# The mixer's stages in another order on four engines, with mixing in two halves

## The edit

Each engine's list of stages gets another order and other lags. `mix`, `join`, `conv_first` and the taps are cut so that halves can be listed apart, and the statistics of the layer norm (`moments`) are listed apart from `residual`. One product of the decay's cross block is written as a `tensor_tensor` with a broadcast column in place of a `tensor_scalar` with two scalars. More steps are unrolled ahead of the loop (`peel`), and none is kept back for after it. The arithmetic is the same.

```diff
-            run_steps(sp, n_seq, [(store, 4), (load_x, 1), (load_xT_ahead, 0), (load_following, 0), (blank_rows, 0)],
+            run_steps(sp, n_seq, [(store, 4), (load_xT_ahead, 0), (load_x, 2), (load_following, 0), (blank_rows, 0)],
...
-            def mix(b):
-
-                pe.wait_ge(s_xt, b.count(1, 1))
-                pe.wait_ge(s_mt, b.count(NB, NB))
-                if b.known() and b.value() == n_seq - 1:
-                    pe.wait_ge(s_y, b.ago(1).count(2, 2))
-                else:
-                    pe.wait_ge(s_bcc, b.ago(-1).count(1, 1))
-                    pe.wait_ge(s_v, b.ago(-1).count(1, 1))
...
+            def mix(half):
+                def run(b):
+                    if half == 0:
+                        pe.wait_ge(s_xt, b.count(1, 1))
+                        pe.wait_ge(s_mt, b.count(NB, NB))
+                    if b.known() and b.value() == n_seq - 1:
+                        pe.wait_ge(s_y, b.ago(1).count(2, half + 1))
+                    elif half == 0:
+                        pe.wait_ge(s_bcc, b.ago(-1).count(1, 1))
+                    else:
+                        pe.wait_ge(s_v, b.ago(-1).count(1, 1))
+                    for m in (2 * half, 2 * half + 1):
...
             run_steps(pe, n_seq, [
-                (in_x(0), 0), (scores, 1), (decay(0), 1), (in_x(1), 0), (decay(1), 1), (in_bc, 0), (step_size, 0),
-                (decay(2), 1), (out(0), 2), (turn_x, 1), (out(1), 2), (squares_sum, 2), (in_z, 0), (cumulate, 0),
-                (mix, 1)], spare=2)
+                (in_bc, 1), (decay(2), 2), (in_x(1), 1), (out(0), 3), (turn_x, 2), (squares_sum, 3), (out(1), 3),
+                (cumulate, 1), (in_z, 1), (mix(0), 2), (scores, 1), (mix(1), 2), (decay(0), 1), (in_x(0), 0),
+                (decay(1), 1), (step_size, 0)], peel=6)
...
             run_steps(act, n_seq, [
-                (exp_decay(0), 1), (y_high, 2), (exp_decay(1), 1), (conv_first, 0), (exp_decay(2), 1), (softplus, 0),
-                (normalise, 3), (squares, 2), (take_bc, 0), (take_x, 1), (x_high_next, 0), (take_sums, 2),
-                (keys_high, 1), (silu_z, 0), (cum_high, 0), (silu_conv, 0)], spare=2)
+                (conv_first(1), 2), (take_x, 3), (take_sums, 4), (take_bc, 2), (cum_high, 2), (normalise, 5), (silu_z, 2),
+                (x_high_later, 0), (silu_conv, 2), (exp_decay(0), 2), (y_high, 3), (exp_decay(1), 2), (squares, 3),
+                (softplus, 1), (exp_decay(2), 2), (conv_first(0), 1), (keys_high, 2)], peel=8)
...
-                dve.tensor_scalar(to_s[32:64, 1, :], cum[32:64, P:2 * P].bitcast(F32), to_s_sel[32:64, 0:1], -1.0,
-                                  ALU.mult, ALU.mult).then_inc(s_to_s, 1)
...
+                dve.tensor_tensor(to_s[32:64, 1, :], cum[32:64, P:2 * P].bitcast(F32),
+                                  to_s_sel[32:64, NT:NT + 1].to_broadcast([32, P]), ALU.mult).then_inc(s_to_s, 1)
...
             run_steps(dve, n_seq, [
-                (join, 2), (residual, 3), (mask_g, 1), (weigh(0), 1), (negate, 3), (weigh(1), 1), (taps(0), 0),
-                (weigh(2), 1), (bias_dt, 0), (taps(1), 0), (log_decay, 0), (taps(2), 0), (cum_parts, 0), (prep_once, 0),
-                (keys_low, 2)], spare=2)
+                (residual, 3), (weigh(0), 1), (bias_dt, 0), (moments, 3), (weigh(1), 1), (negate, 3), (weigh(2), 1),
+                (log_decay, 0), (taps(0, 0, 1, 2, 3), 0), (taps(1, 0, 1, 2, 3), 0), (cum_parts, 0),
+                (taps(2, 0, 1, 2, 3), 0), (join(0), 1), (mask_g, 0), (join(1), 1), (prep_once, 0), (keys_low, 1)], peel=6)
...
             run_steps(pool, n_seq, [
-                (skip, 1), (y_low, 2), (inv_std, 3), (add_squares, 2), (x_low_next, 0), (inv_rms, 2), (spread_cum, 0)],
-                spare=2)
+                (spread_cum, 1), (x_low_later, 0), (y_low, 2), (inv_std, 3), (add_squares, 2), (skip, 1), (inv_rms, 2)],
+                peel=6)
```

More of the change, by code:

```diff
@@ L187, in mixer_phase @@
         to_t_sel = sb("to_t_sel", [ROWS, H])
-        to_s_sel = sb("to_s_sel", [ROWS, NT])
+        to_s_sel = sb("to_s_sel", [ROWS, NT + 1])
         e_x = sb("e_x", [P, NB, H, P])
@@ L417, in turn_x @@
                 last.then_inc(s_T, 1)
-            def mix(b):
-                pe.wait_ge(s_xt, b.count(1, 1))
-                pe.wait_ge(s_mt, b.count(NB, NB))
-                if b.known() and b.value() == n_seq - 1:
-                    pe.wait_ge(s_y, b.ago(1).count(2, 2))
-                else:
-                    pe.wait_ge(s_bcc, b.ago(-1).count(1, 1))
-                    pe.wait_ge(s_v, b.ago(-1).count(1, 1))
[L428 to L437, removed]
+            def mix(half):
[10 more added lines that the diff above has]
+                    for m in (2 * half, 2 * half + 1):
+                        for c in range(NT):
+                            for a in range(2):
+                                h = 2 * m + a
+                                last = pe.matmul(ps_y[HD * a:HD * a + HD, m, P * c:L], x_t[:, c, HD * h:HD * h + HD],
+                                                 mt[:, h, 2 * P * c:2 * P + P * c], start=(c == 0), stop=(c == NT - 1))
+                    last.then_inc(s_Y, 1)
+                return run
             def out(c):
@@ L478, in _, with conv_first, run @@
             act.activation(a_neg[:, :], a_neg[:, :], ACT.Exp).then_inc(s_whi_a, 1)
[L480 to L488, removed]
+            def conv_first(half):
+                def run(b):
+                    if half == 0 and not b.before(1):
+                        act.wait_ge(s_sx, b.ago(1).count(1, 1))
+                    act.wait_ge(s_xc, b.count(2, half + 1))
+                    for m in (2 * half, 2 * half + 1):
+                        act.activation(conv[:, m, :], ps_xc[:, m, :], ACT.Identity,
+                                       bias=cb[:, m:m + 1], scale=cw[:, m, D_CONV - 1:D_CONV]).then_inc(s_tap, 1)
+                return run
             def exp_decay(j):
@@ L545, in x_high, with x_high_later @@
                 act.activation(xT_hi[:, b.par, :, :], xT_f[:, b.par, :, :], ACT.Copy).then_inc(s_xhi, 1)
-            def x_high_next(b):
-                if not (b.known() and b.value() + 1 >= n_seq):
-                    x_high(b.ago(-1))
+            def x_high_later(b):
+                if not b.before(1):
+                    x_high(b)
             def take_sums(b):
@@ L606, in prep_out, with taps @@
                                   ).then_inc(s_wout, 1)
-            def taps(i):
+            def taps(i, *ms):
                 def run(b):
-                    for m in range(MI):
+                    for m in ms:
                         if i == 0:
@@ L645, in run @@
                     dve.wait_ge(s_gm, b.count(1, 1))
-                    if not b.before(1) and j == 0:
-                        dve.wait_ge(s_Y, b.ago(1).count(2, 2))
+                    if j == 0:
+                        if b.before(1):
+                            dve.wait_ge(s_wout, MI + 2)
+                        else:
+                            dve.wait_ge(s_Y, b.ago(1).count(2, 2))
                     dve.scalar_tensor_tensor(out=mt[:, :, P * j:P * j + P], in0=e_x[:, j, :, :], scalar=1.0,
@@ L667, in cum_parts @@
                 if b.before(1):
-                    dve.wait_ge(s_sel, 12)
+                    dve.wait_ge(s_sel, 13)
                 else:
@@ L679, in cum_parts, with join, run @@
                                   cum[32:64, 0:P].bitcast(F32).unsqueeze(1).to_broadcast([32, NT, P]),
-                                  to_s_sel[32:64, :].unsqueeze(2).to_broadcast([32, NT, P]), ALU.mult)
-                dve.tensor_scalar(to_s[32:64, 1, :], cum[32:64, P:2 * P].bitcast(F32), to_s_sel[32:64, 0:1], -1.0,
-                                  ALU.mult, ALU.mult).then_inc(s_to_s, 1)
-            def join(b):
-                dve.wait_ge(s_xd, b.count(1, 1))
-                for half in range(2):
-                    dve.wait_ge(s_Y, b.count(2, half + 1))
[L689 to L696, removed]
+                                  to_s_sel[32:64, 0:NT].unsqueeze(2).to_broadcast([32, NT, P]), ALU.mult)
+                dve.tensor_tensor(to_s[32:64, 1, :], cum[32:64, P:2 * P].bitcast(F32),
+                                  to_s_sel[32:64, NT:NT + 1].to_broadcast([32, P]), ALU.mult).then_inc(s_to_s, 1)
+            def join(half):
+                def run(b):
+                    at = slice(2 * half, 2 * half + 2)
+                    if half == 0:
+                        dve.wait_ge(s_xd, b.count(1, 1))
+                    dve.wait_ge(s_Y, b.count(2, half + 1))
+                    dve.tensor_tensor(ps_y[:, at], ps_y[:, at], xd[:, at], ALU.add).then_inc(s_t1, 1)
+                    if half == 0:
+                        dve.wait_ge(s_zs, b.count(1, 1))
+                        if not b.before(2):
+                            dve.wait_ge(s_yhi, b.ago(2).count(1, 1))
+                            dve.wait_ge(s_ylo, b.ago(2).count(1, 1))
```

(20 more changed lines are left out.)

## The computation

```python
def mixer(x):                                   # 32 x 256 x 256
    z, xc, Bm, Cm, dtm = split(x @ in_proj_w.T) # 512, 512, 8, 64, 64 columns
    dt = softplus(Bm + dt_bias)
    xc = silu(depthwise_causal_conv(xc, conv_w, conv_b))   # 4 taps
    a_bar = exp(dt * -exp(A_log))               # decay of each head and token
    # scan over tokens, 8 heads of 64: h = a*h + b x^T;  y = h c
    y = scan(a_bar, Cm, dtm, xh=xc.reshape(..., 8, 64))
    y = (y + xh * D_param) * silu(z)
    y = y / sqrt(mean(y * y) + 1e-6) * norm_w
    return y @ out_proj_w.T
x = layernorm(x + mixer(x))
# cross attention and experts follow
```

## Where the time went without the edit

| | before |
|---|---|
| median of 3 runs | 2448.85 us (2448.59 to 2463.16) |
| profiled execution | 2449.33 us, span 2447.3 us |
| busy, whole span | PE 87%, DVE 68%, ACT 57%, POOL 45% |
| items of the mixer from 200 to 800 us | 22 |
| TensorE's granted clock there | 0.86 to 0.88 of full speed |

### One profiled run, no edit

One profiled execution on the slowest core, in us unless ns is written; L12 is line 12 of the kernel. 1 busy time (PEld: TensorE's weight loads), 2 busy tenths in 40 slices (PEclk: granted clock), 3 DMA queues, 4 the chain that ended last, 5 costly groups with the idle time before them and its releaser, 6 DMA issues. The chain is left out here.

```text
span 2447.3 us, 53349 instructions
## 1 busy us (share of the span) xinstructions
PE 2131.4 (87%) x15868; PEld 1917.9 (78%) x15869; DVE 1668.8 (68%) x4452; ACT 1386.3 (57%) x2937; POOL 1092.1 (45%) x1344
## 2 busy tenths in 40 slices
PE   6777777777776769899999999999996999999968
PEld 6766677667766768788888888888885999999944
DVE  7566556655666543366677677677675799999966
ACT  5555555555555553376666666666663555555525
POOL 2443434443444320114344344343343577777767
PEclk9888888888888789999999999999998999999965
DMA  7333323333333015422222222222221877777648
GB/s 270 116 109 139 117 104 107 134 123 104 104 130 130 22 70 203 163 66 83 89 72 73 77 69 77 77 69 75 72 72 63 270 253 259 258 259 260 225 151 288
DMA packets 178777, 330.47 MB, mean 135 GB/s; under 512 B 26300, under 2 KB 52932, under 8 KB 178692
## 3 DMA queue, kind: packets, MB, share of 16 engines
q1 hardware_dynamic: 165732, 293.75, 36.3%
q0 software_dynamic: 12960, 35.67, 3.9%
HBM read 176.20 MB, written 153.15 MB: 135 GB/s over the span
## 5 line engine op out<-in xcount | busy, mean ns | idle before, releaser
L1586 ACT ACTIVATE b_wk_f<-b_ps_s,b_nmx 128x77 f32<-128x77 f32 x1024 | 233.7, 347 | 16.6 <-DVE b_nmx L1632 16.6
L1594 ACT ACTIVATE b_pT<-b_ps_pT 77x1024 f32<-77x1024 f32 x128 | 130.7, 1021 | 142.3 <-PE b_ps_pT L1490 142.3
L2053 ACT ACTIVATE c_hid<-c_ps_h,c_b_c 128x256 f32<-128x256 f32 x284 | 111.3, 475 | 162.9 <-PE c_ps_h L116 162.8
L2183 POOL DMA_INDIRECT made_scratch<-c_o_s,c_to x142 | 160.0, 1127 | 91.2 <-issue 46.0
L672 DVE SCALAR_TENSOR_TENSOR a_cum<-a_p,a_of_part,a_cum_hi 64x256 fp32r<-64x256 f32 x32 | 15.2, 476 | 266.1 <-ACT a_cum_hi L570 266.1
L1857 POOL DMA_INDIRECT sent_scratch<-b_x_t,b_pos x128 | 128.1, 1001 | 141.7 <-DVE b_x_t L1728 101.9
L461 PE MATMUL a_p<-a_one_col,a_s_all 128*128 128x1 f32 x128 | 31.5, 350 | 174.1 <-POOL a_s_all L815 174.1
L1648 DVE TENSOR_TENSOR k_wk_lo<-b_ps_oT,k_wk_lo 128x512 fp32r<-128x512 f32 x128 | 88.0, 687 | 130.5 <-ACT k_wk_lo L1600 130.5
L461 PEld LDWEIGHTS a_p<-a_one_col,a_s_all 128*128 128x128 f32 x128 | 28.8, 313 | 180.3 <-POOL a_s_all L815 100.0
L1575 ACT ACTIVATE b_qT<-b_ps_q,b_bq_s 128x256 f32<-128x256 f32 x256 | 107.5, 471 | 105.6 <-PE b_ps_q L116 104.4
L114 PE MATMUL c_ps_o<-w,c_h_hi 128*128 x568 | 161.5, 284 | 4.7 <-DVE c_h_lo L2088 4.6
(11 more groups left out here) (311 smaller groups left out, 8234.0 us busy)
## 6 DMA issues: line engine op xcount, KB each, us to landing
sent_scratch<-r_none SPq DMA_DIRECT2D x90, 780.0 KB, 6.2
b_wq_hi<-parts_scratch SPq DMA_DIRECT2D x18, 1024.0 KB
b_wq_lo<-parts_scratch SPq DMA_DIRECT2D x18, 1024.0 KB, 5.1
k_wk_hi<-parts_scratch SPq DMA_DIRECT2D x18, 1024.0 KB
k_wk_lo<-parts_scratch SPq DMA_DIRECT2D x17, 1024.0 KB
d_got<-made_scratch SPq DMA_DIRECT2D x32, 512.0 KB, 4.9
keys_scratch<-k_k_s SPq DMA_DIRECT2D x8, 1232.0 KB, 4.7
b_kz<-keys_scratch SPq DMA_DIRECT2D x64, 154.0 KB, 2.8
```

Of the source, the lines that this page charges most:

```text
L1586: last = act.activation(pe_[:, u.par, c, :], s_scores[:, c // (C // GM), c % (C // GM), :], ACT.Exp, bias=nmx[:, u.par, c:c + 1])
L1594: act.activation(pT[:, u.par, :, :], ps_pT[0:LK, :, :], ACT.Copy).then_inc(s_pTc, 1)
L2053: last = act.activation(hid[:, t.par, T * m:T * m + T], ps_h[t.par][:, m // 2, T * (m % 2):T * (m % 2) + T], ACT.Gelu, bias=b1_c[:, head.p ...
L2183: pool.indirect_dma_start(routing.made, bass.IndirectOffsetOnAxis(to[:, t.slot, c:c + 1], 0), o_s[:, t.par, c, :], None).then_inc(s_sent[t ...
```

## Timing with the edit

The edit saved 9.2% of the run time.

The kernel after takes 2223.27 us (median, 2221.24 to 2232.53) against 2448.87 us: ratio 0.9077, 95% interval 0.904 to 0.9113, or 226 us less. The forecast was 2240 us, range 2205 to 2305. The mixer issues its last store at 665.5 us of the profile instead of 891.9 us, which is 226 us earlier: the whole change lies in the mixer. An item takes 19.68 us instead of 27.27 us (from the starts of `y_high`: 64.43 to 241.57 us for nine items, 71.21 to 343.94 us for ten before).

What follows compares the result with a forecast made beforehand. The prediction took the mixer as bound by order, not an engine, with TensorE the limit afterwards. 31 items x (27.3 - 20.4) = 214 us, less a few for filling: 2448.85 - 209 = 2240 us, range 2205 to 2305.

Steps and rivals of the forecast that it cites:

- TensorE's wait of 5.9 us would vanish: Mixer, before the sum of squares: putting the squares about one step earlier removes TensorE's stall of 5.9 us per item.
- z, the projection behind that wait, would run at the higher clock, at most 3 us: TensorE's matmuls of z, averaging 433 ns against 295 ns elsewhere, get the higher clock without the stall: at most 3 us.
- VectorE's product in tensor form, part of the decay's cross block, would fall from 1910 ns to about 415 ns: Decay's cross block: the product takes about as long as its neighbour, 415 ns, giving VectorE 1.5 us back.
- TensorE becomes the limit, at 17 to 18 us: Mixer item in the new order: TensorE's work of 17 to 18 us sets the limit, with ScalarE next to it.
- the first half of the mixing is joined while the second is multiplied: Mixer: splitting the mixing lets the first half's join overlap the second half's multiplication; no separate size given.
- The sum: Whole mixer: 31 items x (27.3 - 20.4) = 214 us, less a few for filling, so 2448.85 - 209 = 2240 us.
- 5 us for filling: Mixer: a few us taken off the 214 us gain for filling a longer pipeline, leaving 209 us.
- the 2 to 3 us of waits put on top: Mixer item: leftover waits beside TensorE's work, as decays and exponentials alternate through one PSUM tile; item about 20.4 us.
- a ring of over 28 us through the shared PSUM tile: Decay, exponential, turn, z and SiLU alternate through one tile; time 2475 us; chance 0.02 for slower by over 1%.

## Review

### Why the direction and the size came out, and which steps failed

**The main cause is one serial ring through the four engines' lists, opened by where two stages stand.** In the kernel before, VectorE's addition of the step size's bias was listed behind the third weighing. ScalarE waited 4.3 us per item for it in front of the softplus, with the squares listed behind that; TensorE waited 5.9 us in front of the sum of squares, and ran z after it at a granted clock of 0.50. The cumulated sums and with them the next item's decays came behind z, which closes the ring. With nothing but that bias moved up in the kernel before, the time fell from 2448.11 to 2249.3 us (one execution); with ScalarE's squares moved ahead of the softplus too, it was 2228.58 us. The whole change measures 2223.27 us, and in its trace ScalarE's wait for the bias is gone as well.

**That TensorE's wait of 5.9 us would vanish: right, with half of the cause named.** It is 0.5 us per item. The prediction laid it to the place of the squares in ScalarE's list. That was only the last link. The bias that held ScalarE up came first, and moving it alone took TensorE's wait to 1.5 us.

**That z, the projection behind that wait, would run at the higher clock, at most 3 us: right, and the term was 2.2 us.** The granted clock of z's stretch was 0.50 before, behind 5.9 us of idle TensorE, and 1.00 with the bias alone moved up, behind 1.5 us. First to last start of its 24 matmuls fell from 5.05 to 2.84 us.

**That VectorE's product in tensor form, part of the decay's cross block, would fall from 1910 ns to about 415 ns and give VectorE 1.5 us: wrong.** It took 1975 ns. With the old form put back the kernel took 2223.02 us, the same. The length comes from GpSimd's 2.04 us instruction beside it, the spreading of the cumulated sums, with which it ends: with GpSimd made to start after the product, the product took 274 ns. The Trainium skill, page "SBUF — State Buffer", section "Who interferes with whom", says that a VectorE instruction with two inputs in SBUF contends with a GpSimd instruction that reads SBUF, and that copies, casts and `tensor_scalar` can contend in their two-port modes. This case agrees on the first, with 1975 ns for the tensor form beside GpSimd and 274 ns without it; the form with two scalars took 1909 ns beside GpSimd, and no run shows in which mode it ran.

**That TensorE becomes the limit, at 17 to 18 us: wrong.** VectorE did, busy 97%. The prediction had VectorE at 15.8 us per item and took 1.5 us off; it became 19.1 us, since the product did not shrink and four small instructions with both inputs in SBUF grew by 2.8 us together, beside GpSimd's work in the new order. That GpSimd lengthens these four too is read from where they end in the trace; a run shows it for the product alone. TensorE's work was 18.4 us: its clock gave back 2.2 us, not 3, and the 20.1 us of the one window that the prediction read are 20.5 us over six. That VectorE set the item is shown by the kernel after with GpSimd's spreading behind VectorE's product: VectorE's product took 1.7 us less, an item 1.27 us less, and the kernel 2183.45 to 2190.21 us.

**That the first half of the mixing is joined while the second is multiplied: hardly, and a gain from it is not shown.** In the item looked at, VectorE reaches the first join at 415.7 us, while the second half is multiplied from 414.6 to 416.1 us. With the halves multiplied one straight after the other the kernel took 2224.51 us, the same; a mixing in one piece was not run.

**The sum.** Forecast: 31 x (27.3 - 20.4) = 214 us, less 5 us for filling. Measured: 31 x (27.27 - 19.68) = 235 us, less some 9 us that the ends of the mixer took back, since the last store moved by 226 us. The item was 0.7 us shorter than forecast, with another engine as its limit than the one named. TensorE's work was above the 17 to 18 us of the forecast, and the 2 to 3 us of waits put on top were 1.3 us, 19.68 - 18.4, of which 0.9 us stand in front of the decays for ScalarE's exponentials, as the forecast had it. These two errors partly cancel, and VectorE's 19.1 us happened to lie close to the forecast's TensorE with its waits: that the total came within 17 us is in part luck. The slower outcome that the prediction allowed for, a ring of over 28 us through the shared PSUM tile, did not come: an item takes 19.68 us.

**What stays open.** That the same two moves make the gain inside the whole change, which moves nearly every stage, was not tested by putting them back there. The two stages moved alone and the whole change end within 6 us of each other with VectorE at 87% and at 97%. No run says what the new order would give if none of VectorE's instructions fell beside GpSimd's.

### What to carry to other kernels

Where several in-order engines each wait and none is full, follow one item in order of time through the waits until the ring closes, and look for the small stage whose input was long ready but which is listed behind a late one: here a bias and the step behind it, 0.16 and 0.17 us, moved ahead of two weighings, were worth 199 us in the one execution measured. Before adding up an engine's durations for a new order, ask what will then run beside them. Where an instruction is far longer than its size and ends with another engine's, look at that engine first: here another form changed nothing (1909 and 1975 ns), and another order made it 274 ns.

### What the runs showed of the hardware that was not expected

VectorE instructions with two inputs, both in SBUF, that started after a GpSimd instruction took until its end: 2 elements per partition took 1234 ns instead of 161, and 128 elements 1975 ns instead of 274. One that started 0.12 us before the GpSimd instruction kept its 0.41 us. VectorE's busy share counts this time as work. A weighing with one input in PSUM kept its 1.21 us beside GpSimd, and layer norm statistics with a single input their 0.37 us. And where TensorE's wait was shortened from 5.9 to 1.5 us, the granted clock of the stretch behind it was 1.00 instead of 0.50, so that the shorter wait paid half as much again as it measured: 2.2 us beside 4.4 us.
